# A redrawn order table for four merged instruction streams

## What was changed

Only the four strings of ORDER change, those of PE, ACT, DVE and POOL. Every stream keeps its steps and their order; no instruction, wait or transfer is added, removed or resized. What changes is the interleaving of the streams on each engine, from the start of the program to its end. The string of PE, the one that the text goes into:

```diff
     PE=(
-        "2L 4S 6L 2S 2L 9S 6L 2S 2L 3S T S 6L T S 2L 2P S T S 6L 2P 2L S L T S 2P T S 2P 2L T 3S 2P S T 2P 2S T 2S 2P S L "
-        "2P 2S L S 2L 2S T S 6L T S 2L S L S 5L S 2P S 2L T S 2P 2L S L T S 2L 2P 3L S T 2P 2L 2S 2L S 2L T S 2L 2P 2S T "
-        "3L 2S 2L 2P 2L S T 6L 2S 2P 2S 2P S T S 4L S 3L S T S 2P 6L S 2P 3L S T 5L S 3L T 2P S 5L S T 6L S 2P 5L 2S 3L S "
-        "4L T S 3L 2P 2L 2S T 2P 3L 2S 2L T S 2L 2P 4L 2S 2P 2S 3L S 6L S T 2S T 6L S 2P 3L S 2P 5L S T 2L S L T 4L 2P S "
-        "8L S T 5L S 2P 2L 2P 3L S 2L S L S T 3L 2S P T P 2S P T 3L 2S P S 4L S 2P 8L 2S 2T 2L 2S 2T 3L S 2T P S T S T S "
-        "6L S T 2L 2S 2T P 3L T S 2L 2S P 2T S T 6L T S 3L S P 11L 2S 2T 2L 2S T 4L 2S 2T 4L S 2T S P 4L T 3L S P 5L 2S L "
-        "T S 3T S P 4L S 2L 2S 2L S 2T S 2L 2T S 2L 2S P 2L 2S 2T 3L 2T 3S P 6L 2S 2T 2L T 2S T 2S 3L P 4L S 2T 2L 3T 2S "
-        "2T 6L P 2S 2L T S P 3S 6L S T 2L S T S T 2S 3L T 2S 3L S L T S T S 2L T P S T S T P S 6L 2S T 2L T 2S 2T P S 2T "
-        "S 6L S T S 2L S 2T S P 3L 2S T 2L S 2L T S T S 2L T S T S T S P S 6L 2T P S 2L 2T 2S P 2T S 6L 2T S 2L 2S P 2S "
-        "3L 2T S 4L 2S T S 2L S T S T P S 2T 2S 6L 2T S 2L S 2T S P S 3L S T S 2L T S T P S 2T 2S 6L P S 3L S 3L S 2L S "
-        "2T 4L S T S 2L T S T P S T 2S T 6L T S T S 2L S T L 2T 2S P 2S 4L S L 2T 2S 2T S P S 2L T 2S T L S T S T S T P "
-        "2S T 2S T P L 2T S 2L T P 4T 6L P T 2L T L P 26L "
+        "2L 3S 6L 3S 2L 11S 6L 3S 2L T S 2P S 6L T S 2L P T S P 6L T S 2L 2P S L T S 2P 2L T 3S 2P S T 2S 2P 2S T S 2P L "
+        "2S 2P 2S L S 2L T 3S 6L T S 3L S 2P 5L S T 2L 2P S 2L T 2P S L 2P S T 2L S T 3L 3S 2L 2P 2L S T 2L 2S 2L 2S 2P "
+        "3L S T 2P 2L 2S 2P 2L S 7L 2S 6L S T 2S T S 6L 2P 3L S 2P 5L T S 3L T S 5L 2P 4L S 2L 2P S T 5L S T 3L 2P 4L 2S "
+        "3L S 2L T S 2P S 3L 2S 2L T 2P 4L S 2L S 2P 2S 3L 2S 6L S T S 6L S 2L S L S T 2P S 5L T S 2P 3L S T 4L 2P 5L S "
+        "3L 2P S T 5L S T 2L 2P 5L 2S L S 2P T 3L 2S P T S 3L P S 4L S 2P 8L 2S 2T 2L S 2T 3L 3S P S 2T S 6L 2T S 2L 2S P "
+        "S 2T S T 3L S T 2L 2S P 2T S 6L 2T S 3L 2S P 11L 2S 2T 2L 2S T 4L S T S 4L S 2T S P 4L 2T 3L S P 5L 2S L 2S 6L "
+        "2S 2L 2T S 2L T S T S 2L T S T P 2L S 2T S 3L S T P S 2T 6L T 2S 2L 2S 2T P 3L S 2T 3L 2S L S P 2L S 3T S T P 6L "
+        "2T 2L 2T 2S P 6L 2S 2L 4S 3L T S T S 3L S L S T S T 2L S 2T S P S 2T 2S 6L P S 2L 4T 2S P 6L 2S 2T 2L 2S 2T 3L S "
+        "P 2S 2L 2S L T L S T 2S T 2L S T S T P S T 2S T 6L S 2T 2L P T 2S 2T 2S P 2T S 6L 2T S 2L 2S P 2S 3L 2T S 4L 2S "
+        "T S 2L S T S T P S 2T 2S 6L 2T S 2L 2T P T 3L 2S P 2L 3S 2T S 2T 6L S P 3L 2S T 3L S 2L S 2T S 2L S L S L S T S "
+        "2L 2T P 2S T S T 6L S T S T 3L 2S 2T 5L P 2S P S 2T 2L 2S 2T 2S L P 2S 2T 2S 2T 2S L 2T P 2L S T S T 2S 2T P 6L "
+        "2T S 3L P 2T 5L 2T 2L P 19L "
     ),
...
```

More of the change, by code:

```diff
@@ L280 @@
     PE=(
[12 rows of a table removed]
[12 rows of a table added]
     ),
     ACT=(
[9 rows of a table removed]
[9 rows of a table added]
     ),
     DVE=(
[10 rows of a table removed]
[10 rows of a table added]
     ),
     POOL=(
[3 rows of a table removed]
+        "28L 16A 8L 11A 14L A 3L A 9L A 3L A 2L A 20L 6A Z A Z 4A 17L A 11L A 3L A 2L Z A Z A 4Z 21L 6A Z A Z 4A 13L A 8L "
+        "A 5L A L A 3L A M 2L 6Z 9L 2M 9L M 4L M 16L M 21L M 2L 2M 9L M 9L M 12L 2M 9L M 12L 2M 9L 2M 12L 3M 13L 2M 9L M "
+        "4L 2M 8L 4M 8L 2M 12L "
     ),
```

## The computation

```python
x = _L0_cond_ref(x, cond, ...)        # heads of 64: x + g*attention(mod(norm(x))), then x + g*ff(mod(norm(x)))
x = _L1_cond_ref(x, cond, mask, ...)  # 20 keys, two directions of the mask
x = _L2_cond_ref(x, cond, ..., 16)    # heads of 8: h1 = x + attention(sln(x)) ; h1 + sln(h1)
x = _L3_cond_ref(x, cond, ...)        # heads of 8, causal attention, then an MLP with gelu
```

## Baseline

| | before |
|---|---|
| median of 3 runs | 449.86 us (448.89 to 452.01) |
| the profiled execution | 445.71 us, span 444.0 us |
| granted TensorE clock, mean | 0.977 |
| PE busy | 397.1 us (89%) |
| DVE busy | 304.2 us (69%) |
| ACT busy | 277.7 us (63%) |
| POOL busy | 176.3 us (40%) |

### Its profile

One profiled execution on the slowest core, in us unless ns is written; L12 is line 12 of the kernel. 1 busy time (PEld: TensorE's weight loads), 2 busy tenths in 40 slices (PEclk: granted clock), 3 DMA queues, 4 the chain that ended last, 5 costly groups with the idle time before them and its releaser, 6 DMA issues. The chain is left out here.

```text
span 444.0 us, 9426 instructions
## 1 busy us (share of the span) xinstructions
PE 397.1 (89%) x3196; PEld 261.2 (59%) x3196; DVE 304.2 (69%) x846; ACT 277.7 (63%) x596; POOL 176.3 (40%) x226
## 2 busy tenths in 40 slices
PE   5999898999999999999998898885859599999975
PEld 5645565566755667565565464552527477787653
DVE  4677999559455684547868589873949588876731
ACT  2455564656557665476558856772638376978774
POOL 7712232129232488324885228330313313321300
PEclk9999999999999999999999999996979989999998
DMA  5880340000000021100112300013130313420000
GB/s 153 316 120 2 41 54 0 2 0 1 1 2 0 1 64 35 47 2 8 50 33 68 105 27 2 1 42 102 35 104 18 104 35 101 117 77 12 3 13 12
DMA packets 35007, 21.25 MB, mean 48 GB/s; under 512 B 22928, under 2 KB 31504, under 8 KB 34704
## 3 DMA queue, kind: packets, MB, share of 16 engines
q1 hardware_dynamic: 34960, 20.65, 17.8%
HBM read 16.97 MB, written 3.67 MB: 46 GB/s over the span
## 5 line engine op out<-in xcount | busy, mean ns | idle before, releaser
L1005 ACT ACTIVATE pt<-psum 128x512 f32<-128x512 f32 (+1 forms) x192 | 103.1, 560 | 74.2 <-PE psum L1644 24.4
L1213 DVE TENSOR_REDUCE negm<-psum 128x2 f32<-128x512 f32 x128 | 84.2, 684 | 20.0 <-PE psum L1570 10.2
L782 POOL TENSOR_TENSOR pairsum<-pt 128x256 f32<-128x256 f32 x64 | 47.0, 738 | 97.2 <-ACT pt L1005 96.8
L794 POOL COPY big<-mT 32x1024 bf16<-32x1024 bf16 x32 | 33.2, 1038 | 105.0 <-ACT mT L992 104.1
L1618 PE MATMUL psum<-big 128*128 128x256 bf16 (+1 forms) x256 | 46.9, 265 | 3.4 <-ACT pt L1005 2.7
L1210 DVE TENSOR_REDUCE negm<-psum 128x3 f32<-128x384 f32 x64 | 34.4, 553 | 10.2 <-PE psum L1557 9.6
L1639 PE MATMUL psum<-big 64*128 64x256 f32 x256 | 39.2, 398 | 2.3 <-ACT pt L1005 2.2
L1260 DVE TENSOR_TENSOR oT<-psum,rden 128x256 f32<-128x256 f32 x64 | 26.7, 418 | 19.4 <-ACT rden L1025 18.9
L1686 PE MATMUL psum<-pt,room 128*64 128x256 f32 x256 | 34.7, 392 | 0.2
L1686 PE MATMUL psum<-pt,vpad 128*32 128x256 f32 (+1 forms) x512 | 33.1, 379 | 1.9 <-ACT pt L1005 1.8
L1555 PE MATMUL psum<-big 72*128 72x128 bf16 (+1 forms) x128 | 24.9, 255 | 10.9 <-DMA big<-scratch 10.6
(11 more groups left out here) (183 smaller groups left out, 856.6 us busy)
## 6 DMA issues: line engine op xcount, KB each, us to landing
big<-scratch SPq DMA_DIRECT2D x96, 96.0 KB
scratch<-room SPq DMA_DIRECT2D x48, 64.0 KB, 2.0
adj_s<-adj SPq DMA_DIRECT2D x16, 110.0 KB, 3.9
w0s<-w SPq DMA_DIRECT2D x1, 1536.0 KB, 7.6
w3s<-w SPq DMA_DIRECT2D x1, 1088.0 KB, 10.6
room<-wqk SPq DMA_DIRECT2D x8, 128.0 KB, 3.3
xT<-x_t SPq DMA_DIRECT2D x4, 128.0 KB, 2.2
w1s<-w SPq DMA_DIRECT2D x1, 512.0 KB, 8.5
```

The costliest lines, as they stand in the source:

```text
L782: nc.gpsimd.tensor_tensor(pairsum[:, u % SUM_RING, :], pt[:, pt_slot(u), 0:T], pt[:, pt_slot(u), T:2 * T], ALU.add).then_inc(pairsum_ready, 1)
L794: nc.gpsimd.tensor_copy(stacks[SHIFT_ROW:128, b % ROOMS, 0, GH * g:GH * (g + 1), :], mT[SHIFT_ROW:128, at % 2, :].unsqueeze(1).broadcast_t ...
L1005: nc.scalar.activation(pt[:, pt_slot(u), 0:width], psum[:, ST_BANK + u % 2, 0:width], ACT.Exp, scale=EXP_SCALE[layer]).then_inc(pt_ready, 1)
L1213: ins = nc.vector.tensor_reduce(negm[:, g, 0:NT, j], bk.rearrange("p (q k) -> p q k", q=NT), AX_X, ALU.max, negate=True)
```

## A guess before measuring

TensorE was taken to bound the kernel, busy 397.1 of 444.0 us; 8 (waits) + 1.5 (clock) + 1 (tail) = 10.5 us off 449.86 gave some 439.5, predicted as 440 us, range 428 to 453.

## Measured

Run time went down by 3.6%.

The redrawn order is faster: 432.42 us as the median of 4 runs (432.35 to 436.39), against 449.38 us (447.85 to 452.01) of the kernel before in the same comparison. The ratio is 0.9636, with a 95% interval of 0.9579 to 0.9694.

A forecast was written before the change was run, and what follows sets the result against it.

The forecast's parts named there:

- About half of the 15.8 us is filled; the rest has no ready work: At four waits for stacks in blocks 2 and 3: ready steps moved ahead of the waiting scores fill about 8 us.
- Shorter stalls give back 1 to 2 us of the low clock: Around the waits in blocks 2 and 3: shorter stalls spare part of the low TensorE clock, counted as 1.5 us.
- 1 us at the tail: At the end: 19 light steps instead of 26 follow the last values, an MLP moves into earlier idle time, 1 us.
- the 8 us that I had counted: At the four stack waits in blocks 2 and 3: the part of 15.8 us expected to be filled with ready steps.
- the slower case: Steps moved ahead of scores delay later attention; four 5 us waits persist, one or two more open: 456 us, chance 0.17.

## Review

### Why the prediction was right in direction and short in size

The prediction was 440 us, in a range of 428 to 453; the change came to 432.4 us, 17 us less than before instead of 10.

**The main cause.** TensorE stood before the first scores of four attentions of blocks 2 and 3, each time until the copies into their stacks had landed, 15.8 us in all in one execution, and ran at the lower clock around the three long ones of these waits. With the old order untouched, and the copies fed from parts written long before, so that no score had to wait for its own queries and keys, the kernel took 424.0 us instead of 448.7. With the redrawn order the same edit changed nothing (432.25 against 432.42 us): its waits for stacks were 0.2 us. And the redrawn order from 286 us on alone, behind the old order up to there, took 432.6 us: the whole gain lies behind 286 us, where all four waits stood. From the first of the four scores to the last it took 71.9 us before and 58.7 us after, 13.2 us less, as much as the span fell.

**"About half of the 15.8 us is filled; the rest has no ready work".** This is the step that was mis-sized, and its mechanism was only half right. The waits for stacks fell from 15.8 to 0.2 us, by 15.6. (They were not four of about 5 us each, as I had read them, but of 5.2, 5.1, 4.6 and 1.0 us.) I had looked for steps to fill a wait with, and forgot that the wait makes the next one. In an in-order program the score that waits also holds the light step behind it, and that step leads to the next queries and keys, and so to the next stack. From queries and keys to the score that uses them it took 14.3 to 15.2 us before, and no less after, 15.2 to 16.2 us. Before, the next queries and keys ran 9.5, 10.2 and 8.0 us behind a first score. The redrawn order runs them 3.3, 3.4 and 4.7 us behind it, so the next copies start earlier and the next wait is not there to be filled. At the first wait alone filling did much of it: there the queries and keys came 1.9 us earlier, and TensorE reached the score 3.5 us later, with other steps done ahead of it; this is read from the two timelines and was not tested by itself. Edits by hand show that this takes more than one move: the light chain alone at the first wait gave 446.5 us, transposed scores and values alone at three waits 446.8 us, both at two waits 445.9 us, each against some 448.6 us.

**"Shorter stalls give back 1 to 2 us of the low clock".** Too small. The granted clock of the 60 us around the waits rose from 0.86 to 1.00; with two levels of 1.2 and 2.4 GHz, 0.86 means 0.14 x 60 / 0.5 = 16.8 us at the lower one. There 16 values products took 1.93 us, and 1.07 us at the full clock 4 us later. For the products whose spans lie in the three low stretches of before, TensorE was busy for 13.8 us, and for 9.5 us with the same products in the redrawn kernel: 4.3 us. Over the whole execution its busy time fell by 3.6 us, since the kernel after has low stretches of its own. The page "TensorE: Matmul & The Clock Gate" of the Trainium skill, section "HAM oscillation — how this bites in real kernels", describes a wait for a transfer that leaves the clock low for the work behind it, and takes half of the low time as its price. The trace agrees with the pattern; half of 16.8 us would be 8.4 us, an estimate by that page, and the measured 4.3 us decides. Part of the low time was waiting anyway, and not every product takes twice as long there: two turns at L1511 took 0.63 us at the low clock and 0.44 us at the full one.

**"1 us at the tail".** Of about the right size: from the last values product (425.5 us before, 413.4 after) to the end it took 18.5 us before and 17.4 after. The second product of an earlier MLP, which ran behind the last values before, now runs ahead of them; the last MLP took 6.6 us instead of 5.4, at a low clock.

**The sum.** TensorE's idle time is the span less its busy time. In the profiled executions:

| kernel | span | PE busy | PE idle |
|---|---|---|---|
| before | 444.0 us | 397.1 us | 46.9 us |
| after | 430.8 us | 393.5 us | 37.3 us |
| before, its stacks fed from old parts | 424.3 us | 393.1 us | 31.2 us |
| before, with both moves by hand at two waits | 444.8 us | 402.5 us | 42.3 us |

With the waits taken out of the old order, idle time fell by 15.7 us, as much as the waits, and busy time by 4.0 us. The redrawn order takes 15.6 us of the same waits out, but its idle time fell by only 9.6 us: 6.0 us came back in small new waits, such as TensorE's for maxima before a score (0.8 to 3.4 us) and for exponentials before the values (1.8 to 3.5 us). So the 8 us that I had counted lie near the net 9.6 us in part by luck: I had half of the stack waits stay, where nearly all went and others came. Such new waits are of the kind that I had named for the slower case, steps moved ahead that delay what is behind them; they cost less than what was won. The 9.6 us and the 3.6 us of busy time make the 13.2 us of span. The other 3.8 us of the 17.0 us between the medians are not in this pair of profiles, as the profiled execution of before was shorter than all 36 timed ones. Most of those ran at a lower mean clock (0.961 to 0.973 against 0.977), but one at 0.977 took 449.72 us, so the clock alone does not account for these 3.8 us; where they lie stays open.

What stays open: which of the many moves of the redrawn table are needed for the full gain beyond the two that were tried by hand, and what keeps its clock up where both moves by hand did not.

### What to carry to other kernels

Where in-order streams are merged, ask of a long wait not only what could fill it, but what stands behind it and whether that leads to the next wait; a chain that feeds its own successor has to be followed on all engines that it passes through, as one step left ahead of it on one engine took back most of its lead here. To price a wait, feed it from data that is ready and leave everything else as it is: one such run showed 24.7 us between the medians (19.7 us of span in the profiled executions) behind 15.8 us of visible waits, and a second one on the changed kernel showed that none was left. Count the work that gets done in a stretch, not only the busy share.

### What was not expected of the hardware

Taking waits away is not yet time gained. With both moves by hand at the first two waits TensorE waited 11.5 us less for stacks, and the median fell by 2.7 us (445.9 against 448.6). Other waits took back 6.9 us, and the clock stayed at 1.2 GHz for 0.23 x 60 / 0.5 = 27.6 us of the 60 us around the waits, instead of 16.8, and 16 values products took 1.94 us there. It fell once behind a wait of 2.2 us and once at waits of 1.4 and 1.3 us, where in the kernel before it fell at waits of about 5 us. What the redrawn order does to keep it at 1.00 there was not isolated.

The busy share misled in the same stretch: 50.5 us busy were 428 products by hand, and 54.8 us were 584 in the redrawn order. The page "Perfetto Trace Analysis" of the Trainium skill, section "Identifying the Most-Contended Engine", warns that matmul busy time is no good measure of how close TensorE is to its limit; here the trace agrees. The page's reason is that the products are pipelined; here the low clock is another, though the two stretches do not hold the same products.
